# Router logits with the padded weights held, one transpose back, and another turn order

**Trace summary.** One profiled execution on the slowest core, in us unless ns is written; L12 is line 12 of the kernel. 1 busy time (PEld: TensorE's weight loads), 2 busy tenths in 40 slices (PEclk: granted clock), 3 DMA queues, 4 the chain that ended last, 5 costly groups with the idle time before them and its releaser, 6 DMA issues.

```text
span 987.7 us, 23413 instructions
## 1 busy us (share of the span) xinstructions
PE 948.6 (96%) x7925; PEld 933.3 (94%) x7925; DVE 754.6 (76%) x2134; ACT 629.6 (64%) x1584; POOL 659.2 (67%) x1161
## 2 busy tenths in 40 slices
PE   5987999999999999999999999999999999999896
PEld 4776999999999999999999999999999999999786
DVE  2667888878887787788788778888877888788652
ACT  2656766666667666667676676767666666765542
POOL 3578767666766776677667766766776676676651
PEclk9999999999999999999999999999999999999999
DMA  6310001111110011111001111110011111000000
GB/s 182 106 54 28 28 8 32 38 38 39 38 38 23 18 37 37 37 37 37 21 16 37 37 37 37 37 33 14 26 37 37 37 37 37 11 1 12 12 23 22
DMA packets 41378, 34.91 MB, mean 35 GB/s; under 512 B 12744, under 2 KB 41072, under 8 KB 41328
## 3 DMA queue, kind: packets, MB, share of 16 engines
q1 hardware_dynamic: 41328, 34.27, 11.3%
HBM read 25.85 MB, written 8.39 MB: 35 GB/s over the span
## 4 chain that ended last, share of the span: by engine, by line
PE 87%; ACT 2%; POOL 2%; DVE 2%; issue 1%; ACTq 0%; POOLq 0%; DVEq 0%
PE pH L821 18%; PE pH L803 18%; PE pV L540 9%; PE pB L540 7%; PE pC L540 5%; PE pD L540 5%; PE pA L540 5%; PE pH L806 3%; PE pB L692 2%; PE pC L651 1%; PE pD L651 1%; PE pE L651 1%; PE pA L599 1%; ACT work L1002 1%; PE pB L651 1%; PE pE L774 1%
## 5 line engine op out<-in xcount | busy, mean ns | idle before, releaser
L447 POOL TENSOR_TENSOR work<-work,g_row 128x512 f32<-128x512 f32 x96 | 123.4, 1285 | 175.8 <-ACT work L1002 175.8
L1002 ACT ACTIVATE work<-work,small 128x256 f32<-128x256 f32 x320 | 171.3, 598 | 24.2 <-POOL small L444 23.0
L803 PE MATMUL pH<-x2T_hi,w_hi 128*128 128x256 f32 x512 | 149.9, 293 | 2.2 <-DVE work L1276 1.5
L1110 DVE BATCH_NORM_STATS2 st<-work 128x6 f32<-128x256 f32 x384 | 144.7, 419 | 6.6
L821 PE MATMUL pH<-w_hi,hid_hi 128*128 128x256 f32 x512 | 145.3, 284 | 0.0
L440 POOL TENSOR_TENSOR small<-small,half 128x2 f32<-128x2 f32 x192 | 134.8, 702 | 15.0
L803 PE MATMUL pH<-x2T_lo,w_hi 128*128 128x256 f32 x512 | 144.1, 281 | 0.0
L803 PE MATMUL pH<-x2T_hi,w_lo 128*128 128x256 f32 x512 | 144.0, 281 | 0.0
L821 PE MATMUL pH<-w_lo,hid_hi 128*128 128x256 f32 x512 | 142.8, 279 | 0.0
L821 PE MATMUL pH<-w_hi,hid_lo 128*128 128x256 f32 x512 | 142.8, 279 | 0.0
L803 PEld LDWEIGHTS pH<-x2T_hi,w_hi 128*128 128x128 f32 x512 | 97.1, 190 | 3.0 <-issue 2.8
(11 more groups left out here) (237 smaller groups left out, 3136.2 us busy)
## 6 DMA issues: line engine op xcount, KB each, us to landing
x_sb<-in_x SPq DMA_DIRECT2D x32, 256.0 KB, 2.8
xT_sb<-in_xT SPq DMA_DIRECT2D x32, 256.0 KB, 3.0
out<-work SPq DMA_DIRECT2D x32, 256.0 KB, 2.3
ctx_sb<-in_ctxT SPq DMA_DIRECT2D x32, 120.0 KB, 2.1
work<-in_w1T SPq DMA_DIRECT2D x1, 1024.0 KB, 8.3
work<-in_w2T SPq DMA_DIRECT2D x1, 1024.0 KB, 10.8
work<-in_basisT SPq DMA_DIRECT2D x1, 256.0 KB, 3.9
work<-in_WqT SPq DMA_DIRECT2D x1, 256.0 KB, 4.3
```

The costliest lines, as they stand in the source:

```text
L447: pool.tensor_tensor(zg[:, :, :], z[:, :, :], each(g_row), ALU.mult).then_inc(s_g, 1)
L803: pe.matmul(pH[f % 2][:, cols(n, S)], lhs, rhs, start=(m == 0), stop=False)
L1002: a = act.activation(dst[:, c, :], src[:, c, :], ACT.Identity, scale=rstd[k][:, c:c + 1], bias=shift[k][:, c:c + 1])
L1110: t = dve.bn_stats(st[k][:, c, :], src[:, c, :])
```

**Old kernel.**

| | before |
|---|---|
| measured time, median of 3 (lowest to highest) | 988.54 us (988.36 to 989.17) |
| profiled execution: time, span | 989.48 us, 987.7 us |
| TensorE matmuls: busy, share of the span | 948.6 us, 96% |
| VectorE | 754.6 us, 76% |
| GpSimd | 659.2 us, 67% |
| ScalarE | 629.6 us, 64% |
| mean DMA rate | 35 GB/s |

**Reference program.**

```python
def router_ffn(xf):                      # xf: (tokens, 256)
    prob = softmax(xf @ router_w.T + router_b)        # 16 blocks
    _, idx = top_k(prob, 4)
    mask = zeros((n, 16), bool).at[arange(n)[:, None], idx].set(True)
    h = relu(where(mask, xf @ w1.T + b1, 0))          # by blocks of 64
    return h @ w2.T + b2
# the causal self-attention ahead of it
scores = where(triu(ones, k=1), -inf, Q @ K.T / sqrt(256))
x = layernorm(x + attn(x)); x = layernorm(x + xattn(x, ctx)); x = layernorm(x + router_ffn(x))
```

**Change tried.** The logits hold the router weights instead, padded with zeros from 32 to 128 columns, and stream the high and the low part of `x2T` in passes of 256 columns. That gives logits by block x token; ScalarE copies them with the bias into a zeroed 128 x 128 tile (`logit_T`), one transpose (`lt`) turns both halves of the tokens, and VectorE adds the two partial sums in one reduction. The two 128-column passes that add the causal mask become one of 256. Loads, weight products, idle passes and the building of masks are put elsewhere in the first turns. TensorE's and VectorE's lags all fall by one or two, in a list that begins at another step, GpSimd's fall by 3 or 4, the largest from 9 to 6, so that 8 turns are unrolled ahead of the loop instead of 12. On TensorE `ctx` and `lg` move to the end of the turn and `sc`, `s` and `z3t` stand earlier. In the diff, hunks that only carry names along are left out.

```diff
@@ -28,24 +28,24 @@
 
 TURN = {
     "tensor": [
-        ("ctx", 2), ("lg", 5), ("w1", 4), ("y1", 6), ("x1t", 2), ("y0", 6), ("zt", 3), ("qkv", 1), ("g", 2),
-        ("mt", 5), ("cs", 3), ("h0", 5), ("sc", 1), ("cpt", 3), ("s", 2), ("h1", 5), ("cpv", 3), ("v", 2),
-        ("ret", 1), ("h2", 5), ("pt", 2), ("x2t", 4), ("out1", 1), ("h3", 5), ("pv", 2), ("z3t", 3),
+        ("y1", 5), ("x1t", 1), ("lt", 4), ("qkv", 0), ("y0", 5), ("zt", 2), ("g", 1), ("sc", 0), ("mt", 4),
+        ("cs", 2), ("h0", 4), ("s", 1), ("cpt", 2), ("h1", 4), ("cpv", 2), ("v", 1), ("ret", 0), ("h2", 4),
+        ("pt", 1), ("x2t", 3), ("out1", 0), ("h3", 4), ("z3t", 2), ("ctx", 0), ("pv", 1), ("lg", 3), ("w1", 2),
     ],
     "scalar": [
-        ("ln3", 4), ("z3t", 4), ("h3", 6), ("xs", 1), ("ln1", 2), ("ctx", 2), ("ln2", 3), ("x1t", 2), ("lg", 5),
-        ("zt", 3), ("ln4", 4), ("qkv", 1), ("mt", 5), ("g", 2), ("vs", 1), ("cx", 1), ("cs", 3), ("cpt", 3),
-        ("h0", 5), ("sc", 1), ("s", 2), ("h1", 5), ("v", 2), ("ret", 1), ("ln5", 4), ("h2", 5), ("pt", 2),
-        ("x2t", 4), ("ln6", 6),
+        ("ln2", 3), ("lg", 5), ("qkv", 1), ("ln4", 4), ("zt", 3), ("g", 2), ("mt", 5), ("cx", 1), ("vs", 1),
+        ("cs", 3), ("h0", 5), ("cpt", 3), ("sc", 1), ("h1", 5), ("ln5", 4), ("s", 2), ("v", 2), ("ret", 1),
+        ("h2", 5), ("pt", 2), ("ln3", 3), ("x2t", 4), ("z3t", 3), ("ln6", 6), ("h3", 5), ("lt", 4), ("xs", 0),
+        ("ln1", 1), ("ctx", 1), ("x1t", 1),
     ],
     "vector": [
-        ("lg", 5), ("ctx", 2), ("x1t", 2), ("tk", 5), ("y1", 6), ("qkv", 1), ("cs", 3), ("g", 2), ("x2sum", 4),
-        ("sc", 1), ("cpt", 3), ("s", 2), ("h0", 5), ("sl", 1), ("cpv", 3), ("ret", 1), ("h1", 5), ("v", 2),
-        ("pt", 2), ("out1", 1), ("x2t", 4), ("h2", 5), ("z3t", 3), ("h3", 5), ("pv", 2), ("w1", 3),
+        ("qkv", 0), ("y1", 5), ("g", 1), ("cs", 2), ("sc", 0), ("x2sum", 3), ("s", 1), ("cpt", 2), ("sl", 0),
+        ("h0", 4), ("cpv", 2), ("ret", 0), ("h1", 4), ("v", 1), ("pt", 1), ("out1", 0), ("h2", 4), ("x2t", 3),
+        ("z3t", 2), ("pv", 1), ("h3", 4), ("w1", 2), ("lg", 3), ("ctx", 0), ("x1t", 0), ("tk", 3),
     ],
     "gpsimd": [
-        ("cpv", 7), ("ln5", 8), ("ln3", 7), ("out1", 5), ("pv", 6), ("xs", 4), ("w1", 7), ("ln4", 7),
-        ("ln2", 6), ("sc", 4), ("x2sum", 7), ("y1", 9), ("cx", 4),
+        ("ln2", 3), ("x2sum", 4), ("sc", 1), ("y1", 6), ("cx", 1), ("cpv", 3), ("ln5", 4), ("ln3", 3),
+        ("out1", 1), ("xs", 0), ("pv", 2), ("w1", 3), ("ln4", 3),
     ],
 }
...
-        rw_sb, rw_both = sb("rw_sb", [P, KC, NBLK]), sb("rw_both", [P, KC, 2 * NBLK], F32R)
-        rb_row = sb("rb_row", [P, NBLK])
+        rw_sb, rw_both = sb("rw_sb", [P, KC, NBLK]), sb("rw_both", [P, KC, P], F32R)
+        rb_col = sb("rb_col", [P, 1])
...
+        logit_T = sb("logit_T", [P, P])
...
-                load(0, 0)
+                sp.dma_start(xT_sb[0][:, :, :], xT[0].rearrange("(k p) t -> p k t", p=P)).then_inc(s_xT[0], 16)
                 fetch(raw["a"][:, :, :], rows(WqT), "M")
                 fetch(raw["b"][:, :, :], rows(WkT), "M")
...
                 fetch(raw["c"][:, :, :], rows(WcqT), "Mc")
                 fetch(raw["d"][:, :, :], rows(WckT), "Mc")
+                sp.dma_start(ctx_sb[0][:, :, :], ctxT[0].rearrange("(k p) t -> p k t", p=P)).then_inc(s_ctx[0], 16)
+                sp.dma_start(x_sb[0][:, :, :], x[0].rearrange("(t p) e -> p t e", p=P)).then_inc(s_x[0], 16)
...
-                fetch(rb_row[:, :], rb.partition_broadcast(P), "rows")
+                sp.wait_ge(made["fills"], 6)
+                fetch(rb_col[0:NBLK, :], rb.rearrange("(n o) -> n o", o=1), "rows")
...
+            pool.wait_ge(made["ident"], 2)
+            pool.tensor_copy(ident_r[:, :], ident[:, :]).then_inc(made["ident"], 1)
...
+            pool.memset(rb_col[:, :], 0.0).then_inc(made["fills"], 1)
+            pool.memset(logit_T[:, :], 0.0).then_inc(made["fills"], 1)
+            pool.memset(rw_both[:, :, :].bitcast(F32), 0.0).then_inc(made["fills"], 1)
...
                 after(pool, s["xh"], b + 1)
                 pool.tensor_tensor(x_lo[:, :, :], xT_sb[par][:, :, :], x_hi[:, :, :].bitcast(F32), ALU.subtract)\
                     .then_inc(s["xl"], 1)
+                if isinstance(b, int) and b == 0:
+                    mask_tiles()
...
                     .then_inc(s["ctxl"], 1)
-                if isinstance(b, int) and b == 0:
-                    mask_tiles()
-                if isinstance(b, int) and b == 1:
+                if isinstance(b, int) and b in (1, 2):
                     pool.wait_ge(made["rounded"], ROUNDED["w1_hi"])
-                    for k in range(KC):
-                        for part in (slice(0, FF // 2), slice(FF // 2, FF)):
-                            t = pool.tensor_tensor(w1_lo[:, k, part], raw_w1[:, k, part],
-                                                   w1_hi[:, k, part].bitcast(F32), ALU.subtract)
-                    t.then_inc(made["ffn_rest"], 1)
-                if isinstance(b, int) and b == 2:
+                    k = 2 - b
+                    for part in (slice(FF // 2, FF), slice(0, FF // 2)):
+                        pool.tensor_tensor(w1_lo[:, k, part], raw_w1[:, k, part],
+                                           w1_hi[:, k, part].bitcast(F32), ALU.subtract)\
+                            .then_inc(made["ffn_rest"], 1)
+                if isinstance(b, int) and b in (2, 3):
...
+                    for k in (4 * b - 8, 4 * b - 6):
+                        pool.tensor_tensor(w2_lo[:, k:k + 2, :], raw_w2[:, k:k + 2, :],
+                                           w2_hi[:, k:k + 2, :].bitcast(F32), ALU.subtract)\
+                            .then_inc(made["ffn_rest"], 1)
...
+            pe.wait_ge(made["ident"], 3)
+            spin(0, {0: 8})
...
-            def weights():
-
+            def keys_weight():
...
+
+            def context_weight():
+
...
             def qkv(b, par):
-                ready(pe, b, ("ident", 6))
-                spin(b, {0: 9})
+                spin(b, {0: 1})
                 ready(pe, b, ("rest", REST["qkv_lo"]))
...
             def sc(b, par):
-                spin(b, {0: 9, 1: 2})
+                if isinstance(b, int) and b == 0:
+                    keys_weight()
+                spin(b, {1: 2})
...
             def ret_(b, par):
+                if isinstance(b, int) and b == 0:
+                    context_weight()
...
-                if isinstance(b, int) and b == 0:
-                    weights()
...
             def s_(b, par):
+                ready(pe, b, ("ident", 6))
                 after(pe, s["Gl"], b + 1)
                 for k in range(KC):
                     pe.matmul(pB[:, 256:512], G_hi[:, k, 0:P], x1T_both[:, :, k, 0:P], start=(k == 0), stop=False)
                 for k in range(KC):
                     pe.matmul(pB[:, 256:384], G_lo[:, k, 0:P], x1T_hi[:, k, 0:P], start=False, stop=False)
-                pe.matmul(pB[:, 256:384], ident_r[:, :], causal_r[:, :], start=False, stop=True)
                 terms = []
                 for k in range(KC):
                     terms += split(G_hi[:, k, P:S], G_lo[:, k, P:S], x1T_hi[:, k, :], x1T_lo[:, k, :])
-                for n, (lhs, rhs) in enumerate(terms):
-                    pe.matmul(pB[:, 0:256], lhs, rhs, start=(n == 0), stop=False)
-                pe.matmul(pB[:, P:256], ident_r[:, :], causal_r[:, :], start=False, stop=True).then_inc(s["s_mm"], 1)
+                for lhs, rhs in terms:
+                    pe.matmul(pB[:, 0:256], lhs, rhs, start=False, stop=False)
+                pe.matmul(pB[:, P:384], ident_r[:, :], causal_r[:, :].unsqueeze(1).broadcast_to([P, 2, P]),
+                          start=False, stop=True).then_inc(s["s_mm"], 1)
...
-                for c in range(TC):
-                    at = 2 * NBLK * c
-                    for k in range(KC):
-                        pe.matmul(pE[:, at:at + 2 * NBLK], x2T_hi[par][:, k, cols(c)], rw_both[:, k, :],
-                                  start=(k == 0), stop=False)
-                        mm = pe.matmul(pE[:, at:at + NBLK], x2T_lo[par][:, k, cols(c)], rw_both[:, k, 0:NBLK],
-                                       start=False, stop=(k == KC - 1))
-                mm.then_inc(s["lg_mm"], 1)
+                terms = []
+                for k in range(KC):
+                    terms += [(rw_both[:, k, :], x2T_hi[par][:, k, :]), (rw_both[:, k, :], x2T_lo[par][:, k, :])]
+                product(pE[:, 0:S], terms).then_inc(s["lg_mm"], 1)
+
+            def lt(b, par):
+                after(pe, s["logit_T"], b + 1)
+                pe.transpose(pE[:, 256:256 + P], logit_T[:, :], ident[:, :]).then_inc(s["lt_mm"], 1)
...
                 act.activation(flat(x_hi), flat(xT_sb[par]), ACT.Copy).then_inc(s["xh"], 1)
+                if isinstance(b, int) and b == 0:
+                    first_weights()
...
+                    act.wait_ge(made["fills"], 7)
```

(93 more changed lines are left out.)

7 lines of the change are left out of this document (1 added, 6 removed).

**Forecast.** The prediction took TensorE, through its matmul slots a batch, to bound the kernel. From 988.5 us it took 13 off for the full pipeline, added 2 for the end and took 3 off for the start: 975 us, range 967 to 982.

**Outcome.** Run time went down by 1.2%.

| | before | after |
|---|---|---|
| measured time, median of 4 (lowest to highest) | 988.45 us (987.53 to 989.17) | 976.69 us (973.38 to 978.17) |
| profiled execution: time, span | 989.48 us, 987.7 us | 977.26 us, 975.5 us |

The change made the kernel 11.8 us faster: ratio 0.9877, 95% interval 0.985 to 0.9904. The interval reaches from 9 to 15 us.

A forecast was written before the change was run, and what follows sets the result against it.

The forecast's parts named there:

- 13 us less in the full pipeline: TensorE in the full pipeline: 0.41 us of matmul slots saved a batch, over 32 batches, on the engine setting the end.
- 3 us less at the start: First batches: weight products spread into waits, nine fewer warm-up passes and later x and ctx loads give back some 3 us.
- 2 us more at the end: Last batches: waits rule there and the new ScalarE turn lengthens them, so 2 us of the saving is taken off.
- The count of matmul slots under the first term: TensorE logits and causal mask: fewer slots save 0.31 us a batch on logits and 0.10 us on the mask.
- slot of 0.11 us for a mask pass: Causal mask on TensorE: a 128-column pass takes 0.11 us; two (0.22) become one of 256 columns (0.12).
- at most small new waits: Full pipeline: the new turn order was expected to bring small new waits at most; no size given.
- nearly a rotation of the old one: Turn order of the engines: said to stay almost the old order rotated, the ground for expecting little new waiting.
- the forecast's three reasons: Start: weight products spread into waits, nine fewer warm-up passes, x and ctx loaded later; together some 3 us gained.
- the turn by ScalarE and back: Between logits and top-k: the added ScalarE trip lengthens the last batches; 2 us taken off for the ends.
- The strongest rival: Behind the extra transpose: ScalarE and VectorE steps make TensorE wait 0.5 us a batch, 16 us; 992 us; slower given 0.05.

**Why the prediction was right, and where it was only lucky.**

The forecast was 975 us with a range of 967 to 982; measured were 976.7 us, against 988.4 before. The direction and the size are right. The sum had three terms: 13 us less in the full pipeline, where the traces show 4.2; 3 us less at the start, where they show 2.0; and 2 us more at the end, where they show 6.1 less. The count of matmul slots under the first term holds, what became of it does not, and the errors cancelled. That the total came out so near is luck.

Some words for what follows. The mark of a batch is its one transpose of `struck`, and the period is the distance between the marks of two batches in the full pipeline. `cpv` is TensorE's product of the cross-attention's weights with the values; it reads `prcT_lo`, which VectorE makes. `h1` is the step ahead of `cpv`. The `y` steps are the two products, 24 matmuls each, that hold the hidden units `hid` as weights and stream `w2`. What a step takes is the distance from its first weight load to that of the next step, as the mean of 20 batches; the slots below are such distances too.

**The main cause: four matmul slots fewer a batch on the engine that sets the end.** TensorE is busy for 200.00 of 200 us in the full pipeline, and a matmul of 16, 32, 64 or 128 columns takes 0.11 us there, hardly less than the 0.12 us of 256 columns. So eight narrow logit matmuls (0.895 us) cost more than four wide ones and a transpose (0.474 + 0.109 us), and two 128-column mask passes (0.231 us) more than one of 256 (0.137 us). That is 0.406 us a batch; forecast were 0.41. (The forecast's slot of 0.11 us for a mask pass can't be read from the row that it names, which gives a start and a duration of 0.27 us; the weight loads give 0.111 and 0.120 us, and 0.137 for the wide pass, where it has 0.12.) With this part alone in the old kernel, its new buffers included, the time was 981.1 us, 7.2 us less than the 988.4 measured beside it, and the period 28.26 us instead of 28.57. That is the larger part of the 11.8 us, and it would be larger still without the slower `y` steps told of below, which took 0.19 us a batch there.

The Trainium skill, page "TensorE: Matmul & The Clock Gate", section "Back-to-back issue gap", says that the spacing of matmuls in a stream with weight loads is set by both instructions, and gives about 81 ns for 128 columns. The trace agrees that a matmul's columns alone don't set it, since 16 columns take as long as 128; but its slots for 16 to 128 columns are 111 to 112 ns, not 81, and these decide here.

**The step that failed: "32 x 0.41 = 13 us, all on the engine that sets the end", with at most small new waits.** The period fell by 0.16 us only, which over 32 batches is 5 us. Two things gave 0.41 us a batch back.

- A new wait of 0.23 us ahead of `cpv`. Before, TensorE turned the cross-attention's weights (`cpt`) two steps ahead of `cpv`, with `s` and `h1` between, and VectorE made `prcT_lo` before it reduced the causal scores of `s`. In the new order both are changed: on TensorE `s` stands ahead of `cpt`, which leaves `h1` alone between `cpt` and `cpv`, and on VectorE the three reductions stand ahead of `prcT_lo`. So `prcT_lo`, whose input was there at 419.94 us, begins at 420.64 and ends at 421.05, while TensorE would go on with the first matmul of `cpv` at 421.0 and then wants the next ones 0.12 us apart; it starts them at 421.11 and 421.33. With the two VectorE steps swapped and nothing else, the period went from 28.41 to 28.19 us and the time to 971.8 us. The forecast took the new order for nearly a rotation of the old one, but these few steps that moved cost 0.23 us x 32, some 7 us. The Trainium skill, same page, section "Architectural detail: the array is 16× 32×32, not 1× 128×128", calls VectorE's queue strictly first in, first out; the trace agrees, with `prcT_lo` behind all three reductions though its input was ready.
- Slower `y` steps, 0.18 us a batch (2.747 and 2.838 to 2.887 and 2.878 us), in matmuls that the change doesn't touch. The wider `rw_both` and the new `logit_T` moved every buffer allocated behind them. With these two allocated last and an unused filler in the old place, both steps took 2.747 and 2.837 us again, and the time was 970.9 us; of the 6.0 us between the two traces 2.5 lie in the full pipeline and 3.4 at the start, which differs from run to run. The new logits in the old order had the slow `y` steps (2.893 us), and the new order with the old buffers had the fast ones (2.747 us): it is the places, not the order. The forecast had no such term, and the profile before gave no hint of one.

With both repaired the period is 28.05 us, 0.36 less than in the changed kernel, and the time 968.0 us. So these two are, to some 0.05 us, what the full pipeline gave back.

**The start: forecast 3 us, found 2.0 in the two traces.** The mark of the first batch moved from 104.6 to 102.6 us. Its place is not firm: in the five other traces with the new order it lies between 97.2 and 103.1 us, in the one other with the old order at 105.1. It goes with TensorE's clock. In all six traces with the new start the idle matmuls from 2.3 us on start 0.43 us apart, as at the lower level of 1.2 GHz; the level of 2.4 GHz first comes at 5.5 us in one and at 20.8 us in another, that of the changed kernel. In the latter the records of the granted clock begin only then, and the windows print 1.00 ahead of it, but eight equal float32 matmuls of 256 columns take twice as long before it as behind it:

```profile
17.29 3.71 PE L550 MATMUL pC<-work 128*128 128x256 f32 x8
...
21.25 1.94 PE L550 MATMUL pD<-work 128*128 128x256 f32 x8
```

With 9.5, 12.3, 16.8, 16.9, 20.5 and 24.2 us at the lower level up to the first mark, this mark lies at 97.2, 99.2, 101.6, 102.3, 103.1 and 102.6 us. The kernel before spent 18.7 us there and has it at 104.6, so beside traces with about as much of it (16.9 and 20.5 us) the new start gives some 2 us; no run holds the clock fixed. Of the forecast's three reasons one is wrong: that the weight products now fill waits gains nothing that shows, for with them put back behind `out1` the kernel took 976.1 us. The other two, fewer idle passes and later loads of x and ctx, were not tried.

**The end: forecast 2 us lost, found 6.1 us gained.** The argument was that the turn by ScalarE and back lengthens the last batches. The marks of the last four intervals say 90.8 us before and 84.7 after. The lists of TensorE's waits in this stretch (waited for, us in total, times, longest) tell where it went. Before:

```profile
PE pC L540 <- DVE prcT_lo L1155: 2.8, 2, 2.2
PE pD L540 <- DVE z3T_lo L1104: 1.2, 2, 0.6
PE pC L540 <- ACT work L953: 1.0, 1, 1.0
...
```

After:

```profile
PE pC L550 <- ACT work L975: 1.0, 1, 1.0
PE pH L819 <- DVE hid_lo L1301: 0.8, 2, 0.7
PE pH L819 <- DVE work L1310: 0.8, 1, 0.8
PE pE L550 <- DVE x2T_lo L1138: 0.5, 1, 0.5
...
```

The 4.0 us for `prcT_lo` and `z3T_lo` are gone, some new waits of 0.7 us have come, and the logit transpose doesn't stand in the list: all waits together fall from 6.6 to 3.3 us. With the new logits in the old order these two waits are still there, 4.9 of 8.0 us in all, so it is the order that removes them. The windows of the kernel before show a second item:

```profile
935.00:967.00 32.00, 29.71 (x228) 28.46 (x228) 16.84 (x53) 12.95 (x27) 15.48 (x30) 0.95 0.05 18
```

A mean granted clock of 0.95 is some 3.4 us at the lower level of 1.2 GHz, behind waits that had left TensorE idle for 4.5 us of the 30 before; at most 1.7 us of work were lost there. That is not the main part: with the new logits in the old order the clock was 1.00 in the last batches, and they still took 89.8 us, while the new order with the old logits took 85.4. So the order gives some 5 us at the end. Which of its moves does is open.

The sum that the traces bear out: slots -0.41 us a batch, given back +0.41, smaller steps (half of it a wait ahead of the transposes of `z3t` that is gone, 0.09) -0.18; 4.2 us in all, 2.0 at the start and 6.1 at the end. By the medians, the arithmetic alone gives 7.2 us (3.7 to 8.1 by its interval) and the new order with its start and the old logits 3.7 (2.5 to 5.1), together 11.0 of the 11.8 measured.

The strongest rival, that the added ScalarE and VectorE steps make TensorE wait 0.5 us a batch, did not come about: with the new logits in the old order the transpose took 0.109 us, the four matmuls ahead of it 0.430 where they had taken 0.422, and of the period that the slots and the slower `y` steps leave, nothing is left over for waits (28.57 - 0.41 + 0.19 = 28.35 us, measured 28.26). So TensorE waited for neither. A wait of half that size came from the order instead.

**What to carry to other kernels.**

Cost a matmul by the distance to the next start: where narrow ones take the slot of a wide one, pack the work into full width, even if zeros are computed and a transpose is added. After a change, compare the period of the full pipeline step by step with the one before; a sum of slots that doesn't come out points to slower matmuls or to waits that overlapping records hide, and the median of the whole run can't show two errors that cancel. When a buffer changes its size, allocate it last or compare steps that the change doesn't touch, since the places of the others can matter.

**What the runs showed of the hardware.**

- The pace of a matmul stream depends on where its operands lie in SBUF, in the `y` steps at least. The same 24 matmuls of 256 columns took 2.747 or 2.838 us (`y1` and `y0`) in the four kernels with the old places, one of them in the old order and three in the new, and 2.877 to 2.893 us in those with the moved buffers. By their sizes, everything behind `rw_both` moved by 768 - 60 = 708 bytes in each partition, and what lies behind `logit_T`, the operand `hid` among it, by 512 more. The `y` steps hold `hid` as weights and stream `w2`, which did not move. The steps `h` and `g` hold weights that did not move and stream buffers that moved by 708 bytes, and kept their 0.118 to 0.120 us a matmul. Which buffer and which offset count was not tried. The Trainium skill, page "SBUF — State Buffer", section "Operand start alignment", tells which addresses are legal and says itself that it is not about speed; no run here shows whether alignment is what acts.
- In the kernels with the old places the two `y` steps differ in pace: `y1`, right behind `w1`, ran at 113 to 114 ns a matmul within the step in every batch of the full pipeline, and `y0`, behind transposes or `qkv`, at 118. With the moved buffers both ran at 120. They also hold different halves of `hid` and write different halves of a PSUM bank; no run separates this from what stands ahead of them.
- TensorE's clock first reached its upper level at 5.5 to 20.8 us in the traces of six kernels that begin with the same idle matmuls and weight products. The first batch's transposes ahead of the causal self-attention (`x1t`) then began at 27.1, 27.4, 28.4, 29.9 and 31.7 us after 6.1, 6.7, 8.9, 13.7 and 20.8 us at the lower level (in the sixth, whose last two weight products stand later, at 30.7 after 13.3). So a few us between two runs can come from the clock at the start; no run tests this by itself.
- A plain float32 matmul of 256 columns (the weight products of the first turns) took 0.427 us at the lower level and 0.216 at the upper, one in the rounded format 0.213 and 0.12.
- A transpose of 128 columns took 0.11 us, like any other narrow matmul here.
